# A transformer layer: the attention's output projection moved from the end of a superstep sequence to the head of the next batch

**Trace summary.** How to read it: one execution, slowest core, us unless ns; L and a number is a source line. 1 busy time by engine, 2 the same in 40 slices (tenths; PEclk the granted TensorE clock), 3 DMA queues, 4 the chain that set the end, 5 groups by cost and what they waited for, 6 DMA issues and landing times.

```text
span 835.6 us, 22071 instructions
## 1 busy us (share of the span) xinstructions
PE 721.9 (86%) x7190; PEld 484.4 (58%) x7190; DVE 558.7 (67%) x1511; ACT 428.1 (51%) x933; POOL 474.9 (57%) x599
## 2 busy tenths in 40 slices
PE   1468878887887888778999998999999999999995
PEld 0334545555555555445767776778776555555553
DVE  6466887877787868843656654555455477777776
ACT  2247767766676655643556554555455333333331
POOL 3568767776777653786323322223222677777774
PEclk9778999998999999987999999999999999999998
DMA  9565757675756665634667657566754244454443
GB/s 260 161 195 145 223 155 232 175 237 151 232 174 201 191 200 144 222 122 101 182 170 181 162 140 169 146 168 155 169 139 124 85 142 132 142 149 141 134 119 114
DMA packets 146942, 137.45 MB, mean 164 GB/s; under 512 B 70496, under 2 KB 126560, under 8 KB 146848
## 3 DMA queue, kind: packets, MB, share of 16 engines
q1 hardware_dynamic: 125104, 78.44, 34.6%
q0 software_dynamic: 20880, 57.44, 23.0%
q10 hardware_dynamic: 864, 0.28, 0.2%
HBM read 60.87 MB, written 60.82 MB: 146 GB/s over the span
## 4 chain that ended last, share of the span: by engine, by line
PE 33%; POOL 17%; SPq 16%; issue 11%; DVE 10%; DMA 7%; ACT 3%; ACTq 0%; POOLq 0%; DVEq 0%
PE bank L1229 17%; POOL arena L643 16%; SPq L459 10%; SPq L451 4%; DMA arena<-arena 4%; DVE arena L1028 3%; PE bank L1389 3%; PE bank L1317 3%; PE bank L1340 2%; PE bank L1331 2%; DMA arena<-xs_d 2%; DVE arena L1034 2%; PE bank L1568 1%; DMA arena<-in_jrow 1%; ACT arena L705 1%
## 5 line engine op out<-in xcount | busy, mean ns | idle before, releaser
L1229 PE MATMUL bank<-whi,arena 128*128 (+1 forms) x1376 | 326.1, 295 | 12.0 <-DMA arena<-xs_d 3.7
L1229 PE MATMUL bank<-wlo,arena 128*128 (+1 forms) x688 | 202.4, 294 | 0.0
L633 POOL DMA_DIRECT2D y_d<-arena x144 | 78.0, 541 | 184.2 <-DVE arena L1160 101.2
L1229 PEld LDWEIGHTS bank<-whi,arena 128*128 128x128 f16 x1376 | 136.3, 99 | 60.2 <-issue 10.3
L643 POOL DMA_INDIRECT arena<-y_d,slot x128 | 134.1, 1048 | 42.1 <-issue 38.7
L1028 DVE TENSOR_REDUCE arena<-bank 128x2 f32<-128x512 f32 (+1 forms) x192 | 123.4, 684 | 45.6 <-PE bank L1340 43.5
L705 ACT ACTIVATE arena<-bank 128x512 f32<-128x512 f32 x192 | 104.6, 593 | 77.7 <-PE bank L1340 74.1
L1144 DVE SCALAR_TENSOR_TENSOR arena<-bank,arena 128x176 f32<-128x176 f32 x144 | 49.2, 342 | 122.0 <-ACT arena L801 121.3
L1229 PE MATMUL bank<-xhi,whi 128*128 128x512 f16 (+1 forms) x272 | 94.9, 349 | 3.0 <-DVE arena L1021 2.4
L1229 PE MATMUL bank<-xlo,whi 128*128 128x512 f16 (+1 forms) x272 | 94.7, 348 | 0.0
L1229 PE MATMUL bank<-xhi,wlo 128*128 128x512 f16 (+1 forms) x272 | 94.5, 348 | 0.0
(11 more groups left out here) (189 smaller groups left out, 1355.5 us busy)
## 6 DMA issues: line engine op xcount, KB each, us to landing
y_d<-arena POOLq DMA_DIRECT2D x144, 128.0 KB, 2.5
qk_d<-arena SPq DMA_DIRECT2D x96, 128.0 KB
arena<-qk_d SPq DMA_DIRECT2D x64, 192.0 KB
whi<-in_wall SPq DMA_DIRECT2D x8, 608.0 KB
wlo<-in_wall SPq DMA_DIRECT2D x8, 608.0 KB
arena<-xs_d SPq DMA_DIRECT2D x35, 128.0 KB, 2.2
arena<-in_x SPq DMA_DIRECT2D x16, 256.0 KB
base_d<-arena SPq DMA_DIRECT2D x16, 256.0 KB
```

Of the source, the lines that this page charges most:

```text
L633: nc.gpsimd.dma_start(y_v[i * U + u], yb[:, u]).then_inc(ys_done[u], 16)
L1229: last = mm(dst, a, b, start=start and n == 0, stop=stop and n == 3 * len(pairs) - 1, **more)
```

**Timings so far.**

- median of 3 runs: 833.21 us (830.59 to 843.35)
- the profiled execution: 837.32 us, span 835.6 us
- TensorE busy over the span: 721.9 us (86%)
- VectorE / ScalarE / GpSimd busy: 558.7 / 428.1 / 474.9 us
- stretch 250 to 300 us (attention): TensorE, VectorE, ScalarE busy: 42.78, 39.31, 32.51 us of 50
- granted TensorE clock in that stretch: 1.00

**Task.**

```python
# x: 16 batches x 256 tokens x 256, float32
xn = layernorm(x)
c_kv = xn @ w_dkv.T
q, k, v = xn @ w_q.T, c_kv @ w_uk.T, c_kv @ w_uv.T       # 16 heads of 16
scores = q k^T * scale + alibi_bias (causal)
out = (softmax(scores) @ v) @ w_o.T                       # w_o: the output projection
ffn = shared_expert(xn) + top-4-of-16 experts(xn)
return x + out + ffn
```

**Change tried.** Every projection is issued one place later in TensorE's program: not at the end of superstep 5 ahead of the values, but in superstep 0 of the next batch, behind the turned peaks and ahead of the first scores. Its waits and its arithmetic are the same, and no other engine's program is changed.

```diff
                 if s == 3 and 0 <= n < B:
                     peaks_turned(n, 0)
+                if s == 0 and 3 <= n <= B + 2:
+                    projected(n - 3)
                 for pos in range(2):
                     gu, tu = 2 * g + pos, 2 * (g - LAG_T) + pos
...
                     rows_turned_low(n)
-                if s == 5 and 2 <= n <= B + 1:
-                    projected(n - 2)
                 if 0 <= g - LAG_V < STEPS * B:
                     values(g - LAG_V)
```

**Forecast.** TensorE, busy some 84% during attention, walks supersteps in order; odd batches wait for VectorE, even ones for loads. Odd ends +7.3 us, even 0, tail perhaps 0.7 back, about 1 absorbed: +5.6, 839 us, range 830 to 846.

**Effect.** The kernel now needs 2.3% more time.

The changed kernel takes 848.81 us (median of 10 runs, 842.99 to 857.04), the kernel before 832.83 us (median of 10). The ratio is 1.0227, with a 95% interval from 1.0175 to 1.028: slower, and above the range of 830 to 846 us. That of the changed kernel took 858.51 us, 10 us above its median, and that of before 837.32 us, 4 us above.

The account below looks back on a forecast made before the run.

Parts of the forecast that it names:

- the term for the odd ends: Odd batch ends: scores start later behind the moved projection, five ends at 0.9 us and two at 1.4, 7.3 us in all.
- the forecast's sum of 5.6: Whole kernel: odd ends +7.3 us, even ends 0, tail perhaps 0.7 back, about 1 lost in later load waits.
- The peaks of the odd batches wait for VectorE's read of the positions, and the projection hides it: Odd batch ends: peak transposes need the positions' bank; the projection hides VectorE's read; without it, scores start about 0.9 us later.
- The even ends hide the projection in the wait for the loads of queries and keys: Even batch ends: the projection falls into 2.20 us of idle time ahead of the scores, costing 0.
- VectorE can't hide the delay: Odd batch ends: VectorE's maxima need the delayed scores, so the 7.3 us is not hidden there.
- 0.7 us back at the tail: Kernel's tail: the last values no longer wait for the projection ahead of them, perhaps 0.7 us back.
- Some 1 us of the delay lost in later waits for loads: Later load waits: they should absorb about 1 us of the delay.
- The strongest way to the other side: Query and key loads follow transfers, not TensorE; even waits absorb odd delay, seven batches gain 1.0 us each: 826 us.
- The rival cause: Follow-ups' theory, all batch ends: VectorE stands behind the residual sum, which waits for the projection; about 1.011 per half, no chance given.

**Why the prediction was wrong.**

The forecast was 839 us, slower by less than 2%; the kernel takes 848.81 us, slower by 2.3% (ratio 1.0227, 1.0175 to 1.028). The main cause is the one that was named, and its size is what was missed: at the end of each odd batch the projection had filled the time in which TensorE waits for VectorE to scale the peaks and empty the bank, and now it stands behind that wait and directly ahead of the next scores. With only the odd ends moved the kernel took 856.44 us, a ratio of 1.0256, the whole loss; with only the even ends moved it took 836.7 us, 1.0051 with an interval that holds no change; with the projection moved behind the values but left ahead of the peaks it took 832.66 us, 0.9995.

The step that failed is the term for the odd ends: 0.9 us for five of them and 1.4 for two, 7.3 us in all. With only the odd ends moved the seven odd ends take 16.4 us more than before (91.9 against 75.5, from a batch's first turned peaks, half way through it, past the second ones at its end, to the next batch's scores), within the interval of that kernel's ratio; in the changed kernel's trace, of an execution 10 us above its median, it is 23.2 us. The term priced the projection at the 1.40 us that it had taken at the full clock, and VectorE's work ahead of the peaks at the time that it had taken there:

- **The clock.** TensorE, newly idle ahead of the second peaks (0.63 to 4.18 us with only the odd ends moved), falls to its lower clock, and the projection takes 2.67 us and not 1.40. In the kernel with only the odd ends moved the granted clock was 0.54 and 0.61 in the two stretches around such a projection, and from the second peaks to the scores its seven odd ends take 20.5 us, against 2.0 before. At the full clock one takes 1.62 us, so that seven would be 11.3: of the 18.5 us more, 9.3 are the projection itself and 9.2 are the clock. The peaks go 2.1 us earlier in sum, and 9.3 less 2.1 is 7.2 us, what the forecast had. Its term thus holds to about 1 us for the full clock, and the 9.2 us of the lower one are missing. In the changed kernel's own trace these ends take 19.5 us, of which 8.1 are the clock. This split is worked out from single traces.
- **The long scaling on VectorE.** The scaling of the peaks, 0.17 us alone, took over 2 us in four of the seven odd ends of the changed kernel's trace, three times 3.15 us, and before in two, 2.13 and 2.14 us; it ends with a GpSimd subtraction over 1216 elements of weights. The projection no longer covers it: TensorE stood idle 4.20 us three times, where with a scaling of 3.13 us and the projection ahead of the peaks it was 2.66 us. In that trace from the first to the second peaks the seven odd ends take 5.8 us more than before, and that is the rest of the 23.2. The change doesn't bring the long scalings, though: the kernel with only the even ends moved has three of them. Written as a reduction, the scaling takes 0.17 us in all 32 places, and the changed kernel took 839.1 us (1.005), the kernel before 828.9 us (0.9976).

With this form in both kernels the change costs a ratio of 1.0074, about 6 us, but anything from 0 to 12 us fits, and the medians differ by 10.2 us and the odd ends of the traces by 9.5 us. The 9.5 us have the lower clock in only two of the seven ends (2.7 us), which leaves 6.8 us beside the forecast's 7.3 for them. That the 6 us lie near the forecast's sum of 5.6 shows nothing with an interval so wide. How much of the loss the long scalings bring, by their own length and by what they do to the clock, isn't settled. The kernel with only the odd ends moved lost the whole 2.6% with one long scaling in its seven odd ends, all of them at the low clock; the one with the projection issued at both places (847.81 us, 1.02, from 1.011 to 1.029) should have told the two apart and did not.

Point by point:

- *The peaks of the odd batches wait for VectorE's read of the positions, and the projection hides it*: right. The wait behind the values, nothing or 1.7 us before, is 0.89 to 4.20 us now. The 1.7 us was the scaling held for 2.13 or 2.14 us ahead of that read, as the trace of the kernel before shows; the forecast added 1.4 us there and didn't ask why the wait was longer.
- *The even ends hide the projection in the wait for the loads of queries and keys*: right. In the changed kernel one shows 1.91 us of that wait left behind the projection, and the seven sum to 80.8 us against 78.8, and with only the even ends moved to 81.3, so some 2 us where nothing was forecast.
- *VectorE can't hide the delay*: right; from the scores to the next batch's first peaks nothing was made up (114.9 us against 114.7), and the residual sum now waits 36.8 us for TensorE instead of 6.5.
- *0.7 us back at the tail*: from the last batch's scores to the last transpose of outputs the traces show 14.8 us against 16.8, so about 2 us back, more than the 0.7 us that were said.
- *Some 1 us of the delay lost in later waits for loads*: not seen; from the scores to the next batch's first peaks the traces sum to 114.9 us against 114.7.
- *The strongest way to the other side, that those waits absorb the odd ends' delay*: it did not happen. The even ends' sum didn't fall (80.8 us, 78.8 before), and the kernel is slower. That the loads came later with everything else is inferred, not shown.

The rival cause, VectorE standing behind the residual sum at every batch end, wanted about 1.1% for each half. The odd ends alone gave 2.56% (1.85 to 3.27), which excludes it; the even ends alone (0.51%, from -0.24 to 1.26) don't. It also wanted 1% or more of the kernel with the projection behind the values and ahead of the peaks, which gave 0.9995 (0.9936 to 1.0054).

**What to carry to other kernels.**

Work that stands ahead of a wait may be what keeps TensorE's clock up as well as what fills the wait; before it is moved behind the wait, price it at both clocks (here 1.40 and 2.67 us), and look for what makes the wait long where it is longest in the trace. Ask which of the two waits of an iteration the moved work stood in front of: the same move cost about 2 us over seven even ends, where the wait for loads came behind the new place, and 16 us over seven odd ones. When a tiny VectorE operation takes 0.17 us in one place and 3 us in another, look at what GpSimd runs when it ends; another form of the operation may be free of the delay, as here.

**What the runs showed of the hardware.**

VectorE's scaling of 128x16 elements from float32 to float16 in SBUF took between 0.17 and 3.15 us, the longest ones together with GpSimd's subtraction of 2.49 us and the indirect DMA issue ahead of it. The six traces with this form have 64 scalings of more than 0.25 us, short stalls and long ones, and each ends within 0.05 us of the end of a GpSimd subtraction (L577) or DMA issue (L585, L602); none that took 0.17 us overlaps the subtraction. The reduction over one element with the same shapes took 0.17 us in 64 of 64 places in two kernels, ten of them while that subtraction ran. The Trainium skill, page "SBUF — State Buffer", section "Who interferes with whom", says that a tensor_scalar, where its operands allow it, can enter a mode which needs the port pair that VectorE shares with GpSimd, held for a whole instruction, and that a reduction on trn2 never does. The two forms agree with it. Why the scaling was held through two GpSimd instructions in the 3.15 us cases, and why it often took 0.17 us inside a DMA issue, no run here shows.

When only the odd ends were moved, all seven of them took 2.80 us or more from peaks to scores, at the lower clock; in the one read closely TensorE had waited 1.28 and 1.22 us, with the values between. When the scaling was a reduction, the clock was still at 1.00 behind waits of 1.52 and 1.22 us at the same places, and five of the seven ends took 1.62 to 1.68 us. What tips it is left open. Once fallen, in the changed kernel's odd end shown above, it was back at 0.72 in the stretch from 263 to 265 us and at 1.00 in the one behind.
